# TensorE's expert slots as a loop of four, with the fetched rows copied into four fixed places

## The chip, the cores and the metric

The kernel runs on one core of a Trainium2 chip. The metric is the device time of one execution in microseconds. Before the change it is 665.12 us (median of 3 runs, 658.35 to 666.52). The profiled execution is a fourth one, with a time of its own, 665.84 us.

## The reference, cut to what matters

A decoder layer on 1024 tokens (4 sequences of 256) with 256 features: attention, a second block with experts picked by token number, and a third block with attention and a mixture of experts. The change touches the mixture alone:

```python
x2 = rmsnorm(hid, ln2_w).reshape(-1, h)            # 1024 x 256
logits = x2 @ gate_w.T                             # 16 experts
probs = softmax(logits)
top_w, top_i = top_k(probs, 4)                     # 4 experts for each token
top_w = top_w / sum(top_w)
gu = einsum('th,eih->tei', x2, w1)                 # w1: 16 x 352 x 256
g, u = (gu[..., :176], gu[..., 176:])
act = silu(g) * u
down = einsum('tei,ehi->teh', act, w2)             # w2: 16 x 256 x 176
routed = einsum('te,teh->th', wfull, down)         # wfull: the 4 weights of each token
shared = silu(sg) * su @ sh_down_w.T               # a dense part that all tokens pass
return hid + (routed + shared)
```

## The kernel before, in words

The program is written by hand: each engine has its own list of instructions, in the order in which its functions are called, and waits on semaphores for the others.

The mixture does not run all 16 experts on all 1024 tokens. It sorts the 4096 pairs of token and expert by expert and pads them to 47 **slots** of 128 rows; all rows of a slot go through one expert, whose number stands in the small tile `esl`. TensorE reads that number into a register with `value_load` (L1801) and addresses the weights `G` and `wd` with it. In the trace this is one `TENSOR_LOAD`, one `FUSED_REGOPS` and one `SEQ_ASSERT` of TensorE's sequencer.

The work on slot s, by engine:

- **GpSimd** fetches the slot's 128 rows of 1 KB from DRAM by an indirect DMA (`pool_gather`, L1536) into place s % 20 of a ring `RG`: 4 places in `xg`, 8 in `h`, 8 in `hT`. When the slot is done it scatters the 128 result rows to `yb` (`pool_scatter`, L1545). It issues 18 gathers first, then a scatter a slot and the other 29 gathers between the scatters of slots 0 to 37.
- **TensorE** transposes the fetched rows (`pe_turn`, L1731, two slots ahead of their use), multiplies them with the expert's gate and up weights in three passes of high and low parts (`pe_slot_gate_up`, through `matmul3`, L238), transposes the activation (`pe_slot_turn`, L1750) and multiplies with the down weights (`pe_slot_down`, L1762). In iteration s it does turn(s+2), gate_up(s), slot_turn(s-1), slot_down(s-2).
- **ScalarE** in iteration s: silu(s) (L1601), the high part of the turned rows of slot s+2 (`act_turned`, L1594), the result of slot s-2 out of PSUM (`act_slot_out`, L1611), and in some iterations a cast of weights (L1577) or a diagonal (L1620).
- **VectorE**: the turned activation (L1991), the product with the up half (L1985), the low part of the turned rows (L1978), and weights' low parts (L1525) in the first iterations.

In the trace iteration 2 of TensorE begins with its transposes at 511.17 us, iteration 42 at 632.83 us. All 47 iterations of TensorE are written out one after the other. Its waits compare semaphores with constants. The attention of the third block, earlier, is a loop on all engines (`run3`, L1339), so that the trace shows what a loop's own instructions take.

`esl[0:1, n:n + 1]` has a constant place in every written-out slot, and the ring's place of a slot is a constant too. In a loop the first becomes a register address, and the second must repeat after as many slots as the loop's body has.

Of the kernel before, what the change touches and what calls it, by code (L numbers as in the profile page):

```python
# [13 lines left out]
ALU = mybir.AluOpType  # L14
ACT = mybir.ActivationFunctionType
AX = mybir.AxisListType

P = 128
B, T, D = 4, 256, 256
N = B * T  # L20
NT = N // P
GT = NT // 2
KC = D // P
# [27 lines left out]
TAIL_E = {s: s + 8 for s in range(3, 8)}  # L51
EARLY_HIGH = {0: (1, 2), 1: (3,), 2: (4, 5, 6), 3: (7, 8, 9, 10)}
AHEAD = 3
RING = 20
FIRST = 18
SPREAD = 38
OUTS = 8
LANES = 8
PAD = 128
LAST = 3  # L60
KEPT_ROWS = SLOTS - LAST
PICK_AT, PICKS = 37, 3
FREE_FROM, SPENT = 32, 4
HEAD_WARM = (7, 6)
MASKED = -1.0e30
# [10 lines left out]
def decoder_kernel(nc, x_in, tok_in, ctxT_in, wqT_in, wkT_in, wvT_in, woT_in, vec_in, bo_in, ffn_qk_in, ffn_v_in, ffn_o_in,  # L76
                   gate_in, sh_in, gu_in, wd_in, ln2_in, cst_in, ident_in, tri_in, out):
    with ExitStack() as ctx:
# [1272 lines left out]
        with nc.sbuf_tensor("Gf", [P, E3, 2, KC * GW], F32) as Gf:  # L1351
# [64 lines left out]
        picked = [spent[:, j * N:(j + 1) * N] for j in range(LAST)]  # L1416
        yh, yl = (spent[:, (LAST + i) * N:(LAST + i) * N + LAST * D].rearrange("p (j d) -> p j d", d=D) for i in range(2))

        RG = [xg[:, i, :] for i in range(4)] + [h[:, i, :] for i in range(NT)] \
            + [hT[:, i // 4, i % 4 * D:(i % 4 + 1) * D] for i in range(NT)]  # L1420

        def fetched(s):
            return RG[s % RING] if s < KEPT_ROWS else xl[:, s - KEPT_ROWS, 0:D]

        x2d = nc.dram_tensor("x2d", [PAD + N, D], F32, kind="Internal").ap()
        x2w = nc.dram_tensor("x2w", [PAD + N, D + TOPK], F32, kind="Internal").ap()
# [25 lines left out]
        s_yk = [s for pair in zip(s_x, s_w1) for s in pair]  # L1452
        s_yl, s_wr, s_pk = s_castc, s_bo, s_vz
        s_yr = s_tid

        G_PS, U_PS, Y_PS = bank[0:2], bank[2:4], bank[6:8]
        LG_PS, PF_PS, LS_PS = (bank[1], bank[3]), bank[4], bank[5]
# [65 lines left out]
        def expert_low(eng, e, signal):  # L1523
            eng.wait_ge(s_gh, e + 1)
            eng.tensor_tensor(G[:, e, 1, :], Gf[:, e, 1, :], G[:, e, 0, :].bitcast(F32),  # L1525
                              ALU.subtract).then_inc(signal, 1)

        def pool_gather(pool, s):
            if s >= LANES:
                pool.wait_ge(s_ga[s % LANES], 16 * (s // LANES))  # L1530
            if s >= KEPT_ROWS:
                pool.wait_ge(s_xd, DONE + WEIGHED)
            elif s >= RING:
                pool.wait_ge(n4.tr, TURNED + s - RING + 1)
            rows, table = (xl[:, s - KEPT_ROWS, :], x2w[:, :]) if s >= KEPT_ROWS else (RG[s % RING], x2d[:, :])
            pool.indirect_dma_start(rows, None, table, bass.IndirectOffsetOnAxis(ap=tok[:, s:s + 1], axis=0))\  # L1536
                .then_inc(s_ga[s % LANES], 16)
# [36 lines left out]
        def act_expert_high(act, e):  # L1574
            group = next(i for i, es in enumerate(GROUPS) if e in es)
            act.wait_ge(s_g0[group], DONE + 16 * len(GROUPS[group]))
            act.activation(G[:, e, 0, :], Gf[:, e, 1, :], ACT.Copy).then_inc(s_gh, 1)  # L1577
# [6 lines left out]
        def act_silu(act, v):  # L1584
            act.wait_ge(s_gu3, v + 1)
            if v >= 2:
                act.wait_ge(s_am, v - 1)
            act.activation(gs[:, v % 2, :], G_PS[v % 2][:, :], ACT.Silu).then_inc(s_gs, 1)

        def act_turned(act, s):  # L1590
            act.wait_ge(n4.tr, TURNED + s + 1)
            if s >= 2:
                act.wait_ge(s_gu3, SHARES + s - 1)
            act.activation(xTh[:, s % 2, :, :], XT_PS[s % 2][:, 0:D].rearrange("p (q k) -> p q k", q=KC), ACT.Copy)\  # L1594
               .then_inc(n4.hh, 1)

        def act_slot_silu(act, s):
            act.wait_ge(s_gu3, SHARES + s + 1)
            if s >= 2:
                act.wait_ge(s_am, SHARES + s - 1)  # L1600
            act.activation(sg[:, s % 2, :], GS_PS[s % 2][:, 0:INNER], ACT.Silu).then_inc(s_gs, 1)  # L1601
# [27 lines left out]
        def act_moe(act):  # L1629
            for g in range(2):  # L1630
                act_hT4(act, g)
            for g in range(2):
                hT_scalar(act, n4, g, high=True)
            act.wait_ge(s_rt, 4)
            act.activation(pr[:, :, :], lg[:, :, :], ACT.Exp).then_inc(s_rx, 1)
            for v in range(2 * SC):
                act_silu(act, v)
                if v in (1, 2):
                    for k in range(2 * v - 2, 2 * v):
                        act_low(act, k)  # L1640
                for e in EARLY_HIGH.get(v, ()):
                    act_expert_high(act, e)
            act_turned(act, 0)
            act_turned(act, 1)
            for s in range(SLOTS + 2):
                if s < SLOTS:
                    act_slot_silu(act, s)
                if s + 2 < SLOTS:
                    act_turned(act, s + 2)
                if s >= 2:  # L1650
                    act_slot_out(act, s - 2)
                if s in TAIL_E:
                    act_expert_high(act, TAIL_E[s])
                if 10 <= s < 10 + 4 * TOPK:
                    act_diag(act, *divmod(s - 10, TOPK))
            for g in range(4):
                act.wait_ge(s_dn, SHARES + SLOTS + g + 1)
                act.activation(x[:, 2 * g + 1, :], SUM_PS[g][:, 0:D], ACT.Copy).then_inc(s_oe3, 1)
# [63 lines left out]
            mm.then_inc(s_pf, 1)  # L1722

        def pe_turn(pe, s):
            pe.wait_ge(s_ga[s % LANES], 16 * (s // LANES + 1))
            if s >= 2:
                pe.wait_ge(n4.hl, TURNED + s - 1)
            else:
                pe.wait_ge(s_gs, 2 * SC - 1 + s)
            for q in range(KC):  # L1730
                mm = pe.transpose(XT_PS[s % 2][:, q * P:(q + 1) * P], fetched(s)[:, q * P:(q + 1) * P], ident[:, :])  # L1731
            mm.then_inc(n4.tr, 1)
# [20 lines left out]
        def pe_slot_down(pe, s, e):  # L1753
            pe.wait_ge(s_at, s + 1)
            if s >= 2:
                pe.wait_ge(s_oe3, 2 * H3 + s - 1)
            else:
                pe.wait_ge(s_yx, ADDED)
            if s >= KEPT_ROWS + 2:
                pe.wait_ge(s_yl, 2 + s - 1 - KEPT_ROWS)  # L1760
            for c in range(2):
                mm = pe.matmul(YS_PS[s % 2][:, 0:D], aT[:, s % 2, c, :],  # L1762
                               wd[:, bass.ds(e, 1), c, :].rearrange("p a n -> p (a n)"), start=(c == 0), stop=(c == 1))
            mm.then_inc(s_dn, 1)

        def pe_zeros(pe, times, ps):
            for i in range(times):
                pe.matmul(ps[:, :], zb[:, 0:P], zb[:, :], start=True, stop=True, skip_group_check=True)

        def pe_moe(pe):  # L1770
# [24 lines left out]
            pe.wait_ge(s_rt, RT_ESL)  # L1795
            pe.wait_ge(s_sh, DONE + 16 * SC + 16)
            experts = {}
            for s in range(SLOTS + 2):
                for n in {0: (0, 1)}.get(s, (s + 1,)):
                    if n < SLOTS:  # L1800
                        experts[n] = pe.value_load(esl[0:1, n:n + 1], min_val=0, max_val=E3 - 1)  # L1801
                if s + 2 < SLOTS:
                    pe_turn(pe, s + 2)
                if s < SLOTS:
                    pe_slot_gate_up(pe, s, experts[s])
                if 0 < s <= SLOTS:
                    pe_slot_turn(pe, s - 1)
                if s >= 2:
                    pe_slot_down(pe, s - 2, experts[s - 2])
            pe.wait_ge(s_pk, NT + LAST * NT)  # L1810
            for g in range(4):
                pe.matmul(SUM_PS[g][:, 0:D], ident[:, :], x[:, 2 * g + 1, :], start=True, stop=False, skip_group_check=True)
# [570 lines left out]
```

## Time and profile before

| what | value |
|---|---|
| median of 3 runs | 665.12 us (658.35 to 666.52) |
| the profiled execution's own time | 665.84 us |
| its span, first to last instruction | 664.0 us |
| granted TensorE clock, mean of the span | 0.964 |
| TensorE's iterations 2 to 41 of the slots | 511.17 to 632.83 us |
| GpSimd's first 18 gathers | 481.63 to 504.89 us |

The time of an execution is its span and 1.84 us around it. Engines are named PE (TensorE), PEld (its loading of weights), DVE (VectorE), ACT (ScalarE), POOL (GpSimd). "remote" and "another core or an unknown queue" as the end of a wait mean that the profile found no instruction that had just ended and could have released it.

### The profile page before, as it was taken

How to read it: one execution, taken by the hardware profiler on the slowest of the kernel's cores; microseconds unless marked ns; L12 is line 12 of the kernel's file. 1: busy time of each engine (PE TensorE's matmuls, PEld its weight loads, DVE VectorE, ACT ScalarE, POOL GpSimd, SP SyncE). 2: the span in 40 equal slices, each digit the busy share in tenths (PEclk: the TensorE clock that was granted, in tenths of full speed). 3: DMA queues.
4: the chain of work that ended last, by engine and by line, in shares of the span. 5: the costliest groups of instructions: out<-in, count | busy, mean ns of one | idle time of the engine just before them, and what ended most of it. 6: DMA issues, size and time to landing. Idle time of an engine off the chain costs nothing.

```text
span 664.0 us, 13524 instructions
## 1 busy us (share of the span) xinstructions
PE 606.9 (91%) x4052; PEld 535.9 (81%) x4061; DVE 449.8 (68%) x1189; ACT 355.0 (53%) x1124; POOL 310.4 (47%) x397
## 2 busy tenths in 40 slices
PE   8789888999989999999999999979995798789798
PEld 5567667899779999999999999978884696678687
DVE  5685888878667777777877777767873563233465
ACT  2567878444566565756566666645521444333240
POOL 7888887101743333343433333352073565555530
PEclk9799999999999999999999999999996899789799
DMA  5998930290000202020202020506635522223318
GB/s 174 222 141 209 158 37 1 60 342 2 1 0 1 65 1 63 0 63 0 63 0 63 0 63 0 170 1 153 181 87 167 134 80 80 81 72 80 80 59 306
DMA packets 34657, 57.49 MB, mean 87 GB/s; under 512 B 5499, under 2 KB 22651, under 8 KB 34523
## 3 DMA queue, kind: packets, MB, share of 16 engines
q1 hardware_dynamic: 29187, 44.31, 25.1%
q0 software_dynamic: 4368, 11.94, 6.1%
q10 hardware_dynamic: 1056, 0.66, 0.5%
q8 instruction: 25, 0.41, 0.3%
q14 instruction: 21, 0.17, 0.1%
HBM read 40.49 MB, written 17.58 MB: 87 GB/s over the span
## 4 chain that ended last, share of the span: by engine, by line
PE 72%; DVE 7%; another core or an unknown queue 6%; POOL 5%; issue 4%; ACT 3%; DMA 1%; ACTq 0%; SPq 0%; DVEq 0%; POOLq 0%
PE bank L238 45%; PE bank L1762 6%; PE bank L1146 3%; PE bank L1231 2%; PE bank L1138 2%; PE bank L1750 2%; PE bank L509 2%; POOL p L630 2%; PE bank L1687 1%; PE bank L1731 1%; PE bank L525 1%; DMA x<-in 1%; PE bank L1828 1%; PE bank L492 1%
## 5 line engine op out<-in xcount | busy, mean ns | idle before, releaser
L283 POOL TENSOR_TENSOR p_sb<-p_sb,prec 128x256 f32<-128x256 f32 (+1 forms) x128 | 62.4, 508 | 160.9 <-DVE prec L277 160.9
L1545 POOL DMA_INDIRECT yb<-acc,dst x44 | 43.9, 997 | 56.2 <-ACT acc L1611 44.4
L1991 DVE COPY hx<-bank 88x256 f32<-88x256 f32 x47 | 19.8, 421 | 72.1 <-remote 35.7
L620 ACT ACTIVATE p<-bank,nmax 128x256 f32<-128x256 f32 (+1 forms) x128 | 52.6, 425 | 20.3 <-DVE nmax L612 19.7
L630 POOL TENSOR_TENSOR p<-p,rec 128x512 f32<-128x512 f32 x48 | 50.2, 1054 | 16.8 <-DVE rec L625 16.5
L1762 PE MATMUL bank<-wd,hx 88*128 x188 | 53.4, 409 | 0.2 <-DVE G L2026 0.2
L238 PE MATMUL bank<-G,xTh 128*128 x188 | 53.5, 369 | 0.0
L238 PE MATMUL bank<-hTh,w3h 128*128 128x512 f32 x128 | 52.8, 413 | 0.0
L238 PE MATMUL bank<-hTh,w3l 128*128 128x512 f32 x128 | 50.5, 394 | 0.0
L238 PE MATMUL bank<-hTl,w3h 128*128 128x512 f32 x128 | 50.0, 391 | 0.0
L270 ACT ACTIVATE p_sb<-bank,nmax 128x256 f32<-128x256 f32 x64 | 30.5, 476 | 29.4 <-DVE nmax L263 29.4
L612 DVE TENSOR_REDUCE nmax<-bank 128x2 f32<-128x512 f32 (+1 forms) x48 | 32.7, 682 | 13.4 <-PE bank L495 7.7
L1601 ACT ACTIVATE hx<-bank 128x176 f32<-128x176 f32 x47 | 15.0, 318 | 48.8 <-PE bank L238 24.1
L1762 PEld LDWEIGHTS bank<-wd,hx 88*128 88x128 f32 x188 | 35.2, 209 | 4.3 <-issue 0.6
L238 PE MATMUL bank<-wo3h,ctxTh 128*128 128x256 f32 x128 | 38.3, 299 | 0.0
L238 PE MATMUL bank<-wv3h,hTh 128*128 128x256 f32 x128 | 37.0, 289 | 1.1 <-DVE q3l L1112 1.1
L509 PE MATMUL bank<-ident,p 128*128 128x128 f32 x192 | 30.6, 283 | 6.7 <-POOL p L630 5.7
L238 PE MATMUL bank<-wo3l,ctxTh 128*128 128x256 f32 x128 | 36.6, 286 | 0.0
L238 PE MATMUL bank<-wo3h,ctxTl 128*128 128x256 f32 x128 | 36.6, 286 | 0.0
L1750 PE MATMUL bank<-ident,hx 128*88 128x128 f32 x94 | 20.3, 301 | 17.6 <-DVE hx L1985 14.8
L1611 ACT ACTIVATE acc<-bank 128x256 f32<-128x256 f32 x44 | 17.0, 387 | 36.0 <-PE bank L1762 27.5
L238 PE MATMUL bank<-wv3l,hTh 128*128 128x256 f32 x128 | 35.5, 277 | 0.0
(282 smaller groups left out, 2108.1 us busy)
## 6 DMA issues: line engine op xcount, KB each, us to landing
Gf<-in SPq DMA_DIRECT2D x16, 352.0 KB, 4.6
qk<-staged SPq DMA_DIRECT2D x36, 128.0 KB, 6.3
staged<-qk SPq DMA_DIRECT2D x8, 512.0 KB, 8.9
w<-in SPq DMA_DIRECT2D x16, 256.0 KB, 3.1
yb<-zb SPq DMA_DIRECT2D x1, 4096.0 KB
wd<-in SPq DMA_DIRECT2D x1, 2816.0 KB
wv<-in SPq DMA_DIRECT2D x9, 256.0 KB, 3.6
wo<-in SPq DMA_DIRECT2D x9, 256.0 KB, 2.7
```

What stands on the lines that cost most here:

```text
L238: mm = pe.matmul(out, lhs[a], rhs[b], start=(start and i == 0), stop=(stop and i == 2), skip_group_check=check)
L270: act.activation(p_sb[:, k, 0:256], S_PS[k][:, 0:256], ACT.Exp, bias=nmax[:, k, 0:1], accum_out=sums[0]).then_inc(u.ex, 1)
L283: pool.tensor_tensor(p, p, r.to_broadcast(p.shape), ALU.mult).then_inc(u.pn, 1)
L509: mm = pe.transpose(ps[:, (k * job.keys // P + kb) * P:(k * job.keys // P + kb + 1) * P], job.probs(n % 2)[:, k, kb * P:(kb + 1) * P], ide ...
L612: dve.tensor_reduce(nmax1[:, n % 2, job.stats], job.scores(), AX.X, ALU.max, negate=True).then_inc(job.nm, 1)
L620: act.activation(job.probs(n % 2)[:, k, :], job.scores()[:, k, :], ACT.Exp, bias=nmax1[:, n % 2, i:i + 1], accum_out=sums1[:, n % 2, i:i + ...
L630: pool.tensor_tensor(p, p, rec1[:, n % 2, job.stats].unsqueeze(2).to_broadcast(p.shape), ALU.mult)\
L1146: mm = pe.transpose(PT_PS[k][:, i * P:(i + 1) * P], p_sb[:, k, cols], ident[:, :])
L1545: pool.indirect_dma_start(yb[:, :], bass.IndirectOffsetOnAxis(ap=dst[:, s:s + 1], axis=0), ysb[:, s % OUTS, :], None)\
L1750: mm = pe.transpose(AT_PS[s % 2][0:DC, c * P:(c + 1) * P], amx[:, s % 2, c * DC:(c + 1) * DC], ident[:, :])
L1762: mm = pe.matmul(YS_PS[s % 2][:, 0:D], aT[:, s % 2, c, :], wd[:, bass.ds(e, 1), c, :].rearrange("p a n -> p (a n)"), start=(c == 0), stop= ...
L1991: dve.tensor_copy(aT[:, s % 2, :, :], AT_PS[s % 2][0:DC, 0:2 * P].rearrange("p (c k) -> p c k", c=2))\
```

## The change

TensorE's iterations 2 to 41 become a loop of 10 rounds of four slots (`pe_looped`). The numbers of both experts that a slot needs (its own, and that of the slot two before, for the down product) are read anew in each slot, at a register address. The waits in the loop compare with registers. Since the transposes must read from a place that repeats after four slots, ScalarE copies each fetched row tile from the ring into `xg`, place s % 4 (`act_staged`), and TensorE waits for the copy (`s_cp`, which is `s_ctx` reused) instead of the DMA. The ring loses `xg` and has 16 places; GpSimd waits for the copy 16 slots before where it waited for the transposes 20 slots before. The last signal of the weights' low parts is made larger, so that the loop's wait for it holds for all slots.

```diff
-RING = 20
+RING = 16
+LOOP_FROM, LOOP_TO = 2, 42
...
-        RG = [xg[:, i, :] for i in range(4)] + [h[:, i, :] for i in range(NT)] \
+        RG = [h[:, i, :] for i in range(NT)] \
             + [hT[:, i // 4, i % 4 * D:(i % 4 + 1) * D] for i in range(NT)]
         def fetched(s):
-            return RG[s % RING] if s < KEPT_ROWS else xl[:, s - KEPT_ROWS, 0:D]
+            return xg[:, s % 4, :] if s < KEPT_ROWS else xl[:, s - KEPT_ROWS, 0:D]
...
+        s_cp = s_ctx
...
-                pool.wait_ge(n4.tr, TURNED + s - RING + 1)
+                pool.wait_ge(s_cp, DONE + s - RING + 1)
...
+        def act_staged(act, s):
+            act.wait_ge(s_ga[s % LANES], 16 * (s // LANES + 1))
+            if s >= 4:
+                act.wait_ge(n4.tr, TURNED + s - 3)
+            act.activation(xg[:, s % 4, :], RG[s % RING], ACT.Copy).then_inc(s_cp, 1)
...
             for v in range(2 * SC):
+                if v == 2 * SC - 1:
+                    for s in range(2):
+                        act_staged(act, s)
                 act_silu(act, v)
...
+            for s in range(2, 4):
+                act_staged(act, s)
             act_turned(act, 0)
             act_turned(act, 1)
             for s in range(SLOTS + 2):
...
                 if s >= 2:
                     act_slot_out(act, s - 2)
+                if s + 4 < KEPT_ROWS:
+                    act_staged(act, s + 4)
...
         def pe_turn(pe, s):
-            pe.wait_ge(s_ga[s % LANES], 16 * (s // LANES + 1))
+            if s < KEPT_ROWS:
+                pe.wait_ge(s_cp, DONE + s + 1)
+            else:
+                pe.wait_ge(s_ga[s % LANES], 16 * (s // LANES + 1))
...
+        def pe_looped(pe, s, j):
+            gate, down = (pe.value_load(esl[0:1, bass.ds(n, 1)], min_val=0, max_val=E3 - 1) for n in (s, s - 2))
+            pe.wait_ge(s_cp, DONE + s + 3)
+            pe.wait_ge(n4.hl, TURNED + s + 1)
+            for q in range(KC):
+                mm = pe.transpose(XT_PS[j % 2][:, q * P:(q + 1) * P], xg[:, j, q * P:(q + 1) * P], ident[:, :])
+            mm.then_inc(n4.tr, 1)
+            pe.wait_ge(s_am, SHARES + s - 1)
+            pe.wait_ge(s_gld, s + 1)
+            for q in range(KC):
...
+            pe.wait_ge(s_am, SHARES + s)
+            pe.wait_ge(s_at, s - 1)
...
+            pe.wait_ge(s_oe3, 2 * H3 + s - 3)
...
+            pe.wait_ge(s_yx, ADDED)
+            with pe.Fori(0, (LOOP_TO - LOOP_FROM) // 4) as i:
+                for j in range(4):
+                    pe_looped(pe, 4 * i + (LOOP_FROM + j), j)
+            for n in (LOOP_TO - 2, LOOP_TO - 1, LOOP_TO):
+                experts[n] = pe.value_load(esl[0:1, n:n + 1], min_val=0, max_val=E3 - 1)
+            for s in range(LOOP_TO, SLOTS + 2):
```

TensorE, the head of one slot in the middle of the stage, before. `ISA` rows are register arithmetic and the bound's assertion; waits that are an instruction of their own are not shown as rows:

```order
L1801 TENSOR_LOAD esl
L1801 ISA x2
L1731 MATMUL bank<-ident,h 128x128 [waits n4_hl,s_ga6]
L1731 MATMUL bank<-ident,h 128x128
L238 ISA [waits s_gld,s_am,n4_hl]
L238 MATMUL bank<-G,xTh 128x352
```

The same place in the loop's second slot:

```order
L1786 ISA
L1786 TENSOR_LOAD esl
L1786 ISA x3
L1786 TENSOR_LOAD esl
L1786 ISA x2
L1787 REGISTER_ALU
L1790 MATMUL bank<-ident,xg 128x128 [waits n4_hl,s_ctx]
L1790 MATMUL bank<-ident,xg 128x128
L1793 REGISTER_ALU [waits s_am]
L239 ISA [waits s_gld]
L239 MATMUL bank<-G,xTh 128x352
```

A second load with its arithmetic and assertion has come in, the addresses of both are worked out, and one register addition stands ahead of each kind of wait. Two more additions (L1799, L1804) come later in the slot. The matmuls are the same and in the same order. Counted in the built program, the sequencer's own instructions are 13 in a slot before (1 load, 7 FUSED_REGOPS, 1 assertion, 4 waits), and in the loop's four slots together 80: 8 loads, 38 FUSED_REGOPS, 8 assertions, 19 additions, 6 waits, 1 branch. After the loop four loads stand in a row where one stood.

ScalarE, iteration 4 of the slots, after the change:

```order
L1609 ACTIVATE hx<-bank 128x176 [waits s_am,s_gu3]
L1596 ACTIVATE xTh<-bank 128x256 [waits s_gu3,n4_tr]
L1619 ACTIVATE acc<-bank 128x256 [waits s_dn]
L1603 ACTIVATE xg<-hT 128x256 [waits n4_tr,s_ga0]
L1579 ACTIVATE G<-Gf 128x704 [waits s_st30]
```

The fourth row is new: a copy behind the result of slot s-2 and ahead of the cast. Nothing else moves on ScalarE.

## Rows read from the trace of the kernel before

**Rows 1.** Windows: length, busy us (count) by engine, then TensorE clock, DMA share, GB/s.
```profile
core 0: us, PE busy (x) PEld busy (x) DVE busy (x) ACT busy (x) POOL busy (x), PEclk, DMA share, GB/s
76.00:80.00 4.00, 3.02 (x30) 2.02 (x30) 3.08 (x9) 3.94 (x18) 3.36 (x4) 1.00 1.11 151
510.90:632.80 121.90, 104.27 (x563) 91.31 (x562) 52.95 (x148) 45.56 (x142) 69.12 (x68) 0.89 0.31 92
604.10:607.90 3.80, 3.80 (x24) 3.32 (x23) 2.12 (x6) 2.12 (x7) 1.96 (x2) 1.00 0.26 69
```
**Rows 2.** Chain of waits from 495 to 645: start, us, what.
```profile
497.03 10.48 another core or an unknown queue
...
618.27 5.68 another core or an unknown queue
```
**Rows 3.** Timeline of TensorE, one undisturbed slot: start, us, instruction.
```profile
538.25 0.38 PE L1750 MATMUL bank<-ident,hx 128*88 128x128 f32 x2
538.47 1.03 PE L1762 MATMUL bank<-wd,hx 88*128 x4
539.34 0.38 PE L1731 MATMUL bank<-ident,hT 128*128 128x128 f32 x2
...
540.52 0.27 PE L1750 MATMUL bank<-ident,hx 128*88 128x128 f32 x1
```
**Rows 4.** Waits from 511 to 633: who, for whom, total us, times, longest.
```profile
DVE hx L1991 <- remote: 35.7, 8, 6.2
...
ACT hx L1601 <- remote: 19.5, 5, 5.3
```
**Rows 5.** Timeline of GpSimd, 582 to 593.1.
```profile
582.72 0.97 POOL L1545 DMA_INDIRECT yb<-acc,dst  x1 [1.30 <-ACT acc L1611]
583.99 0.99 POOL L1536 DMA_INDIRECT hT<-x2d,tok  x1 [0.30 <-issue]
...
589.47 0.99 POOL L1536 DMA_INDIRECT hT<-x2d,tok  x1 [0.30 <-issue]
593.02 0.98 POOL L1545 DMA_INDIRECT yb<-acc,dst  x1 [2.56 <-ACT acc L1611]
```
**Rows 6.** Timelines of VectorE and of ScalarE, the same stretch.
```profile
591.44 0.42 DVE L1991 COPY hx<-bank 88x256 f32<-88x256 f32 x1 [4.90 <-remote]
...
591.40 0.32 ACT L1601 ACTIVATE hx<-bank 128x176 f32<-128x176 f32 x1 [3.97 <-remote]
...
591.88 0.39 ACT L1611 ACTIVATE acc<-bank 128x256 f32<-128x256 f32 x1
```
**Rows 7.** Lines of TensorE's sequencer: ns min/median/max, first and last start.
```profile
L1801 PEldq TENSOR_LOAD <-esl x3: 297/300/310, 604.1 to 607.8; - x3
L1801 PEldq FUSED_REGOPS  x2: 151/151/151, 604.4 to 606.3; - x2
L1801 PEldq SEQ_ASSERT  x2: 18/18/18, 604.7 to 606.5; - x2
...
L1762 PEldq FUSED_REGOPS  x4: 46/46/46, 605.7 to 607.7; - x4
...
L1748 PEldq EVENT_SEMAPHORE  x2: 51/51/51, 605.5 to 607.4; - x2
...
L1801 PEldq TENSOR_LOAD <-esl x40: 295/302/556, 512.5 to 630.8; - x40
...
L1339 PEldq ALU_OP  x6: 32/32/32, 245.0 to 415.8; - x6
L1339 PEldq COMPARE_BRANCH  x6: 83/215/238, 245.1 to 415.9; - x6
```
**Rows 8.** DMA queues (packets, MB, share), 250 to 400, then 511 to 633.
```profile
q1 hardware_dynamic: 2880, 5.24, 11.3%
issues: line engine op xcount, KB each, median us to landing
...
q8 instruction: 7, 0.11, 0.4%
```

More of the change, by code:

```diff
@@ L1525, in expert_low @@
             eng.tensor_tensor(G[:, e, 1, :], Gf[:, e, 1, :], G[:, e, 0, :].bitcast(F32),
-                              ALU.subtract).then_inc(signal, 1)
+                              ALU.subtract).then_inc(signal, 1 if e < E3 - 1 else SLOTS - E3 + 1)
         def pool_gather(pool, s):
@@ L1764, in pe_slot_down @@
             mm.then_inc(s_dn, 1)
+        def pe_looped(pe, s, j):
[8 more added lines that the diff above has]
+            for q in range(KC):
+                cols = slice(q * GW, (q + 1) * GW)
+                rhs = [G[:, bass.ds(gate, 1), i, cols].rearrange("p a n -> p (a n)") for i in range(2)]
+                mm = matmul3(pe, GS_PS[j % 2][:, 0:GW], (xTh[:, j % 2, q, :], xTl[:, j % 2, q, :]), rhs, q == 0, q == KC - 1)
+            mm.then_inc(s_gu3, 1)
+            pe.wait_ge(s_am, SHARES + s)
+            pe.wait_ge(s_at, s - 1)
+            for c in range(2):
+                mm = pe.transpose(AT_PS[(j + 1) % 2][0:DC, c * P:(c + 1) * P], amx[:, (j + 1) % 2, c * DC:(c + 1) * DC], ident[:, :])
+            mm.then_inc(s_ta, 1)
+            pe.wait_ge(s_oe3, 2 * H3 + s - 3)
+            for c in range(2):
+                mm = pe.matmul(YS_PS[j % 2][:, 0:D], aT[:, j % 2, c, :],
+                               wd[:, bass.ds(down, 1), c, :].rearrange("p a n -> p (a n)"), start=(c == 0), stop=(c == 1))
+            mm.then_inc(s_dn, 1)
         def pe_zeros(pe, times, ps):
@@ L1797, in pe_moe @@
             experts = {}
-            for s in range(SLOTS + 2):
+            for s in range(LOOP_FROM):
                 for n in {0: (0, 1)}.get(s, (s + 1,)):
@@ L1803, in pe_moe @@
                     pe_turn(pe, s + 2)
+                pe_slot_gate_up(pe, s, experts[s])
+                if s > 0:
+                    pe_slot_turn(pe, s - 1)
+            pe.wait_ge(s_yx, ADDED)
[5 more added lines that the diff above has]
+            for s in range(LOOP_TO, SLOTS + 2):
+                if s + 1 < SLOTS:
+                    experts[s + 1] = pe.value_load(esl[0:1, s + 1:s + 2], min_val=0, max_val=E3 - 1)
+                if s + 2 < SLOTS:
+                    pe_turn(pe, s + 2)
                 if s < SLOTS:
                     pe_slot_gate_up(pe, s, experts[s])
-                if 0 < s <= SLOTS:
+                if s <= SLOTS:
                     pe_slot_turn(pe, s - 1)
-                if s >= 2:
-                    pe_slot_down(pe, s - 2, experts[s - 2])
+                pe_slot_down(pe, s - 2, experts[s - 2])
             pe.wait_ge(s_pk, NT + LAST * NT)
```

## The prediction

> **What bounds the kernel now.** I read the windows first, then the chain of waits, then timelines, last the lines of the sequencer. The change touches TensorE's iterations 2 to 41, 511.17 to 632.83 us: 121.7 us for 40 slots, 3.04 us a slot. In that stretch TensorE is busy 104 of 122 us and its granted clock is 0.89 of 2.4 GHz [rows 1]. An undisturbed slot is shorter: from its first L1750 at 538.25 to the next slot's at 540.52 it is 2.27 us, with the array never idle [rows 3]. Forty such slots are 90.8 us, so 30.9 us are lost, to standing still and to a clock at 1.2 GHz after it has stood.
>
> What TensorE stands for: VectorE's copy L1991 waits 35.7 us in 8 waits and ScalarE's L1601 19.5 us in 5 for something the profile calls remote [rows 4]. Both need only signals of TensorE's matmuls. One case in detail: VectorE idles 4.90 us until 591.44 and ScalarE 3.97 us until 591.40, and both go on within 0.04 us of each other, although the matmuls they need were long done [rows 6]. So TensorE's signals arrive late, all together. GpSimd issued indirect DMAs with 0.30 us between most of them from 583.99 to 590.46, and the burst's end comes 0.9 us before the release [rows 5]. The first and longest piece of this kind, 10.48 us from 497.03 [rows 2], ends soon after the 18 gathers, which end at 504.89. That the lateness comes from GpSimd's back-to-back issuing is a reading of coincidences. At 2.27 us a slot GpSimd has no slack: 1.76 DMAs a slot (40 scatters and about 29 gathers in 40 slots, at 0.98 and 0.30 us each, from the last two digits of [rows 5]) are 2.25 us.
>
> A second limit lies just under the first. Between 604.1 and 607.8 TensorE's sequencer does two whole slots, load to load, while it catches up: 1.85 us a slot [rows 7]. The array needs 2.27 us, so the sequencer now has 0.42 us to spare and its work is hidden by the array's.
>
 Loads go up to 556 ns [rows 7]; I allow 0.06 us a slot for these and take 3.0 us. The cover of 0.42 us is used up by the 1.1 us that are added: TensorE's sequencer becomes the bound, and the array is idle 0.7 us of each slot. Forty slots are 120.0 us. This replaces the 121.7 us of before, which was made of 90.8 us of array and 30.9 us of lateness.
>
> **Entry and exit.** Behind the loop three more loads stand in a row, each 300 + 151 + 18 + 3 times 69 ns, 0.68 us: 2.0 us with the array idle. The first round's registers and the move of the wait for `s_yx`: 0.3 us.
>
> **Late signals in the loop.** With a slot of 3.0 us GpSimd's 2.25 us leave it 0.7 us idle in each, so bursts of two DMAs take the place of bursts of six. Bounds: nothing, and the whole 30.9 us of before. I take 2 us, near the lower end, because two DMAs with a gap are nearer to the rows without lateness (the whole stretch 604.1 to 607.9 is at full pace with 1.96 us of GpSimd in 3.8 [rows 1]). More slack helps too: a signal for the product that transposes wait for may now be some 0.7 us later without anyone standing.
>
> **ScalarE's copies.** 40 of the 44 lie in the stretch. A copy of 128x256 out of PSUM takes 0.39 us [rows 6]; from SBUF the price is not shown, I bound it by 0.32 (L1601, smaller) and 0.8 us (twice). ScalarE is busy 45.6 of 122 us [rows 1]; with 16 to 32 us more it is at most 0.65 busy. It is queued behind the result of slot s-2 and ahead of the cast and silu(s+1); silu(s+1) is due only after the next slot's loads and gate product, over 2 us later. Cost on the path: 0. The copies 0 and 1 stand ahead of the last shared silu in a long idle time of ScalarE; 2 and 3 delay the first turned rows by up to 0.8 us, beside TensorE's last shared down product. A copy could stall ScalarE if its row had not landed. Row 43 is gathered behind scatter 32 and copied in iteration 39, five slots on; with copy 43 the last, the margin is some 10 us. Cost 0.
>
> **GpSimd's ring.** Gathers 16 and 17 wait for copies 0 and 1, which are done before the tenth gather. A later gather d waits for copy d-16; its place behind scatter s has d-16 at most s+2 while copies to s+5 are done. No wait comes in. SyncE's queue is unchanged. VectorE's is too, but for one larger signal.
>
> **Instruction fetch.** The written-out slots cause 7 instruction packets of 16 KB on queue 8 in 122 us, with 0.4% of the 16 engines [rows 8], thus some 1.1 us each, ahead of use. No stop of TensorE that I found starts with one, so that dropping them gains 0. Between 250 and 400 us, with four turns of the attention's loop, no packet of that kind is there at all [rows 8]: a loop stays loaded. I charge 0 for a turn beyond the branch. The Trainium skill (Runtime: NRT & Kernel Launch, Instruction fetch mechanics) says that a taken branch out of the two-page window has to fetch its target first, and recommends unrolling. By that rule ten turns would each stop TensorE; in the attention's loop the trace does not agree.
>
> **Sum.** 665.84 (the profiled execution) - 121.7 + 120.0 + 2.0 + 0.3 + 2.0 = 668.4 us. The profiled execution is 0.7 us above the median of 665.12, so I forecast 668 us. A measurement of this kernel, with runs 1.2% apart, can tell about 2% from no change: 651.8 and 678.4 us are the limits.
>
> **Rivals.**
> 1. *The late signals stay.* If what delays them is TensorE's own stream of instructions together with GpSimd's DMAs, the loop has more of the first (the 20 of the sequencer to the 13) and the same DMAs. For it: the releases a little off the bursts' ends. Against: the spells of 604 to 608. Lateness of 12 us or more decides; the middle of the price is half to four fifths of 30.9 us on top of the loop's 122.3, 680 to 690 us, slower. Chance 0.19.
> 2. *The clock falls.* An array that is idle 0.7 of 3.0 us could be given 1.2 GHz. The slot would then be array-bound, near twice 2.27, and full activity would raise the clock again; a quarter of the slots so is 10 times 1.5 us, 15 us: 681 us. Against: from 76 to 80 us TensorE is busy 3.02 of 4 us with the clock at 1.00 [rows 1]. Chance 0.04.
> 3. *Each turn fetches.* 10 times 1.1 us for a packet [rows 8] and about as much again for asking and restarting: 11 to 20 us, 679 to 688 us. This is the mechanism of the skill's rule cited above. Chance 0.03.
> 4. *The sequencer is cheaper than its sum.* If additions and addresses run in the shadow of handing over matmuls, a slot nears 2.5 us and with no lateness the loop is 100 us: 646 to 650 us, faster. For it: the 69 ns contain such handing over. Against: the same price fits every kind of row in the catch-up. It decides below 2.6 us a slot. Chance 0.13.
> 5. *The loop is not entered as such* or changes nothing of TensorE's pace: 2.27 us with the old lateness, 666 us. Its order of instructions speaks against it. Chance 0.02.
>
> **How the numbers follow.** The forecast has 0.59, and its own range is 655 to 678 us: 2.75 us a slot and no lateness below, 3.1 us and some 8 us of lateness above. To hold eight in ten the range takes in the lower part of rivals 1 to 3: 654 to 684 us. Faster by over 2%: 0.13 (rival 4). Slower by over 2%: 0.26 (rivals 1 to 3). Within: 0.61.
>
> **What would show it.** Right: loads of L1786 with a round of 11.7 to 12.1 us for four slots; TensorE busy about 0.76 in the loop; its idle time ended by nothing on other engines; GpSimd idle in every slot; clock 1.00; few remote waits on L1991's and L1601's successors; the 10 us wait at 497 still there. Wrong: gaps of 4 us as before in the loop (rival 1), clock 0.5 (rival 2), packets of queue 8 in the loop (rival 3), rounds under 10.4 us (rival 4). I would be wrong on ScalarE if its copies waited for gathers.

## The result, and the profile of the changed kernel

The changed kernel takes 666.22 us (median of 42 runs, 664.28 to 673.05). The kernel before, run beside it, takes 662.72 us (42 runs, 657.73 to 666.52); the 665.12 us that the prediction stood against came from three of these. The ratio is 1.0066, with a 95% interval of 1.005 to 1.0083: slower by 0.7%, which lies within 2%. The forecast was 668 us. The profiled execution took 668.91 us, its span is 666.9 us against 664.0 before, and the granted clock of the span 0.982 against 0.964. Between the medians of 42 the change is 3.5 us. The lines have moved: the loads in the loop are L1786, its transposes of fetched rows L1790, of the activation L1802, its down product L1806; ScalarE's new copy is L1603, its slot silu L1609, VectorE's copy of the turned activation L2048.

The sequencer's instructions come first: engine, instruction and count, then ns min/median/max, first and last start.

```profile
L1786 PEldq TENSOR_LOAD <-esl x80: 294/300/528, 512.6 to 630.8; - x80
...
L1856 PEldq TENSOR_LOAD <-esl x3: 295/304/313, 633.1 to 634.4; - x3
...
L1852 PEldq COMPARE_BRANCH  x10: 76/208/225, 524.4 to 633.0; - x10
```

The loop runs from its first load at 512.6 to the first load behind it at 633.1: 120.5 us, 12.05 us a round of four slots. Then the windows of the loop and of the ten microseconds ahead of it (columns as in [rows 1]):

```profile
512.60:633.10 120.50, 101.08 (x560) 80.44 (x558) 52.93 (x146) 58.19 (x179) 66.26 (x68) 1.00 0.33 94
501.00:511.00 10.00, 5.70 (x16) 4.51 (x17) 3.43 (x6) 1.86 (x5) 1.89 (x2) 0.50 0.17 45
```

Where [rows 1] had 0.89, the clock in the loop is 1.00, and TensorE is busy 101 of 120.5 us. The waits from 512 to 640 us, which answer to [rows 4] (who, for whom, total us, times, longest):

```profile
PEld bank L1790 <- issue: 23.4, 31, 1.5
...
PEld bank L1790 <- DVE xTl L2035: 11.0, 9, 1.2
DVE hx L2048 <- remote: 8.3, 2, 4.2
```

Of the 35.7 us in 8 remote waits of VectorE two waits are left, 8.3 us, and none of ScalarE's 19.5. TensorE's transposes L1790 stand 23.4 us in 31 waits for "issue", which no engine ends: the sequencer has not got to them. The long late signal ahead of the slots is still there. ScalarE's timeline:

```profile
490.23 0.60 ACT L1590 ACTIVATE gs<-bank 128x512 f32<-128x512 f32 x1 [1.17 <-issue]
490.73 0.71 ACT L1603 ACTIVATE xg<-h 128x256 f32<-128x256 f32 x2
504.56 0.60 ACT L1590 ACTIVATE gs<-bank 128x512 f32<-128x512 f32 x1 [13.12 <-remote]
505.05 0.71 ACT L1603 ACTIVATE xg<-h 128x256 f32<-128x256 f32 x2
```

Before ([rows 2], the piece from 497.03), this last silu of the shared expert ran at 496.16 and the late signal caught the operation behind it, 10.51 us until 507.54. Now it catches the silu itself. Of the 13.12 us some 9.9 are lateness: the last matmul that this silu needs ends at 494.68.

```profile
494.29 0.39 PE L239 MATMUL bank<-hTh,wsl 128*128 128x512 f32 x1
```

GpSimd's 18 gathers run from 480.26 to 503.24; the silu goes on 1.3 us later. What hangs on it (the last shared down product and most of the first slot, up to 511.2) then runs at half clock, as the second window shows. The loop's end, in TensorE's timeline:

```profile
633.19 1.03 PE L1806 MATMUL bank<-wd,hx 88*128 x4
635.80 0.41 PE L1749 MATMUL bank<-ident,xl 128*128 128x128 f32 x2 [1.59 <-issue]
```

The transposes of iteration 42 start at 635.80, before at 632.83. These 2.97 us are the span's 2.9. They come out as follows: the loop's first load at 512.6 is 1.43 us later than iteration 2's transposes at 511.17; the loop takes 120.5; from 633.1 to 635.80 are 2.7 us. The sum is 124.63 us in place of 121.66.

### The profile page after: what moved, and what is told of

Same layout as the page of the kernel before. It is cut to its first block, busy times and chain, and to the rows that moved or that the text cites. A ratio compares the mean times of both kernels' runs of the same rounds, so it can differ in the third digit from the quotient of the medians.

```text
span 666.9 us, 13905 instructions
## 1 busy us (share of the span) xinstructions
PE 606.0 (91%) x4052; PEld 526.2 (79%) x4062; DVE 449.6 (67%) x1189; ACT 369.5 (55%) x1168; POOL 307.3 (46%) x397
## 4 chain that ended last, share of the span: by engine, by line
PE 71%; DVE 9%; issue 9%; POOL 5%; ACT 3%; DMA 1%; another core or an unknown queue 1%; ACTq 0%; SPq 0%; DVEq 0%; POOLq 0%
PE bank L239 46%; PE bank L1147 3%; PE bank L1702 2%; PE bank L1790 2%; PE bank L1232 2%; PE bank L1139 2%; PE bank L510 2%; PE bank L1806 2%; POOL p L631 2%; DVE xTl L2035 1%; DVE hx L2042 1%; PE bank L526 1%; PE bank L1802 1%; DMA x<-in 1%; PE bank L1885 1%
## 5 line engine op out<-in xcount | busy, mean ns | idle before, releaser
L2048 DVE COPY hx<-bank 88x256 f32<-88x256 f32 x47 | 19.8, 421 | 73.4 <-PE bank L1802 35.5
L239 PE MATMUL bank<-G,xTh 128*128 x188 | 51.0, 353 | 0.0
L1609 ACT ACTIVATE hx<-bank 128x176 f32<-128x176 f32 x47 | 14.9, 316 | 51.0 <-PE bank L239 47.3
L1806 PE MATMUL bank<-wd,hx 88*128 x160 | 41.2, 379 | 0.0
L1538 POOL DMA_INDIRECT h<-x2d,tok x24 | 23.9, 997 | 30.9 <-DVE dst L1995 23.9
L239 PE MATMUL bank<-wv3h,hTl 128*128 128x256 f32 x128 | 35.4, 277 | 0.0
L1790 PEld LDWEIGHTS bank<-ident,xg 128*128 128x128 f32 x80 | 8.0, 140 | 34.4 <-issue 23.4
```

The source lines that it names most:

```text
L239: mm = pe.matmul(out, lhs[a], rhs[b], start=(start and i == 0), stop=(stop and i == 2), skip_group_check=check)
L1790: mm = pe.transpose(XT_PS[j % 2][:, q * P:(q + 1) * P], xg[:, j, q * P:(q + 1) * P], ident[:, :])
L1806: mm = pe.matmul(YS_PS[j % 2][:, 0:D], aT[:, j % 2, c, :], wd[:, bass.ds(down, 1), c, :].rearrange("p a n -> p (a n)"), start=(c == 0), st ...
```

## The experiments

All times are medians, each with the kernel before run beside it on the same chip. The first four runs share a median of before of 663.73 us, the next four 663.06, the last three 660.56.

### The copies and the ring alone

The loop is written out again; the copies, the waits for them and the ring of 16 stay.

```diff
-            for s in range(LOOP_FROM):
+            for s in range(SLOTS + 2):
...
-            with pe.Fori(0, (LOOP_TO - LOOP_FROM) // 4) as i:
-                for j in range(4):
-                    pe_looped(pe, 4 * i + (LOOP_FROM + j), j)
...
+                if s >= 2:
+                    pe_slot_down(pe, s - 2, experts[s - 2])
```

> The changed kernel with TensorE's slots written out again; the copies by ScalarE and the ring of 16 stay. Theory (the loop's pace is the sequencer's work; the late signals come from GpSimd issuing back to back at 2.27 us a slot): undisturbed slots of 2.27 us come back and with them remote waits of 25 us or more in VectorE and ScalarE; iterations 2 to 41 take 112 to 125 us; ratio to the kernel before 0.99 to 1.01. Rival (copies or ring cost something): slots of 3 us without remote waits, or a ratio above 1.01.

663.91 us, ratio 0.9997 (0.9963 to 1.003). The late signals are back:

```profile
DVE hx L2035 <- remote: 27.7, 7, 5.3
```

The copies and the ring cost nothing that can be measured, as the prediction had it. It is the loop that removes most late signals and takes their place.

### A cheaper loop

The third and fourth slot of a round take the register of the first and second for their down product: six loads a round.

```diff
-            gate, down = (pe.value_load(esl[0:1, bass.ds(n, 1)], min_val=0, max_val=E3 - 1) for n in (s, s - 2))
+            gate = pe.value_load(esl[0:1, bass.ds(s, 1)], min_val=0, max_val=E3 - 1)
+            kept[j] = gate
+            down = kept[j - 2] if j >= 2 else pe.value_load(esl[0:1, bass.ds(s - 2, 1)], min_val=0, max_val=E3 - 1)
```

> The changed kernel, but the third and fourth slot of each round take the expert numbers for the down product from the registers of the first and second: 6 loads a round instead of 8. Theory (sequencer bound): a load with its arithmetic, assertion and address is 0.64 to 0.74 us, so a round is 10.5 to 10.8 us instead of 12.0 and the loop 106 to 109 us; total 12 to 15 us less than the changed kernel if no late signals come back, 650 to 655 us; up to 5 us of lateness since GpSimd's 2.25 us now fill more of the slot. Rival (VectorE's chain of copy, product and low part, or another engine, sets the pace): a gain of under 5 us.

667.88 us, ratio 1.0067 (1.0045 to 1.0089): a miss. The loads of three rounds came at the pace expected, 10.4 to 10.8 us; the other rounds took 11.6 to 13.6, and the late signals were back. The loads of the first nine rounds, then the waits from 505 to 640 us:

```profile
L1786 PEldq TENSOR_LOAD <-esl x37: 297/302/535, 509.1 to 618.1; - x37
```

```profile
DVE hx L2051 <- remote: 28.4, 7, 5.5
```

The nine rounds from 509.1 to 618.1 are 12.1 us each, just as with eight loads. The sequencer's relief is real, but something else sets the same pace.

### The kernel before with more sequencer work

```diff
+                        if 3 <= n < 43:
+                            pe.value_load(esl[0:1, n:n + 1], min_val=0, max_val=E3 - 1)
```

> The kernel before, written out, with a second load of the expert number in slots 3 to 42, of which nothing is made. The sequencer needs 1.85 + 0.64 = 2.5 us a slot, the array 2.27. Theory: the pace of undisturbed slots becomes 2.5 us, and the late signals shrink, since GpSimd gets some air: iterations 2 to 41 in 102 to 120 us, total 645 to 663 us, not slower than before. Rival (lateness has nothing to do with the pace): 9 us are added to 121.7, total 672 to 675 us.

661.76 us, ratio 0.9957 (0.9928 to 0.9986). Undisturbed slots took 2.5 to 2.6 us instead of 2.27 and the whole was not slower; VectorE still waited 31.5 us in 8 waits for late signals.

```profile
DVE hx L1993 <- remote: 31.5, 8, 5.2
```

A slot of the kernel before can thus be made some 0.3 us longer for nothing.

### The kernel before without its gathers in the slots

The gathers of slots 20 to 43 are left out, with the waits for them. The slots then work on older rows; what TensorE has to do stays the same.

```diff
         def pool_gather(pool, s):
+            if RING <= s < KEPT_ROWS:
+                return
```

> The kernel before without the gathers of slots 20 to 43: these slots work on rows that lie in the ring, so the result is another one. GpSimd has 1.3 us of DMAs in a slot of 2.27. Theory (GpSimd issuing back to back makes TensorE's signals late): remote waits in the slots all but vanish, iterations 2 to 41 take 91 to 96 us, total 634 to 641 us; the 10 us wait behind the first 18 gathers stays. Rival (TensorE's own stream of instructions, or its fetching of instructions, delays its signals): the remote waits stay above 25 us and the total above 655 us.

640.65 us, ratio 0.9614 (0.956 to 0.9668). The window from the first scatter to the 39th (38 slots):

```profile
516.00:606.60 90.60, 87.79 (x530) 79.60 (x529) 48.16 (x136) 44.82 (x135) 43.42 (x43) 0.98 0.24 71
```

That is 2.38 us a slot with TensorE busy 0.97 of it. One remote wait of VectorE is left from 512 to 625 us:

```profile
DVE hx L1997 <- remote: 3.6, 1, 3.6
```

The late signals in the slots hang on GpSimd's gathers.

### Is it the DMAs or a busy GpSimd?

In the kernel before each of these gathers is replaced by one elementwise operation of GpSimd in SBUF.

```diff
+            if RING <= s < KEPT_ROWS:
...
+                pool.tensor_scalar(prod[:, 0:D], prod[:, D:2 * D], cst[:, C_ROW:C_ROW + 1],
+                                   cst[:, C_VAL:C_VAL + 1], ALU.subtract, ALU.mult).then_inc(s_pad, 1)
+                return
```

> The kernel before, with each gather of slots 20 to 42 replaced by one elementwise operation of GpSimd in SBUF of about 1.2 us (128x256, fp32, into a scratch buffer), so that GpSimd is about as busy as with the gathers and in the same order, but issues no DMA for them; the rows of those slots are wrong ones. Theory A (it is the issuing of DMAs that makes TensorE's signals late): remote waits in the slots as few as without the gathers (DVE under 8 us, ScalarE under 8), 637 to 646 us. Theory B (it is GpSimd being busy, or its order, by which the others wait): remote waits or waits on GpSimd as in the kernel before, 656 to 664 us.

642.25 us, ratio 0.9673 (0.9624 to 0.9721). First the window from the first scatter to the 39th, then VectorE's late signals in the waits from 505 to 640 us:

```profile
515.90:607.90 92.00, 87.40 (x536) 79.36 (x534) 48.26 (x137) 45.42 (x137) 78.25 (x67) 0.99 0.24 72
```

```profile
DVE hx L2003 <- remote: 5.6, 1, 5.6
```

GpSimd has its 67 operations as before and is busy 78 of 92 us, more than the 68 of 116 us before, and all but one of VectorE's late signals are gone. Theory A holds: it is the DMAs, not GpSimd's being busy. This run takes away a gather's issue and its transfer together, so it does not say which of the two it is. Transfers that SyncE has issued do not bring the lateness: in the changed kernel's loop, 512.6 to 633.1 us, the DMA engines are busiest in the first 9 us (a digit is the busy share in tenths of a slice of 3 us), there almost only with SyncE's transfers, and the first remote wait of VectorE ends at 553.91.

```profile
DMA  9996231222122212221232121212142314232323
```

### The loop, and the cheaper loop, without gathers

The gathers of slots 16 to 43 are left out in the changed kernel, and in the loop with six loads, by the same edit as above with that kernel's RING of 16.

> The changed kernel without the gathers of slots 16 to 42: GpSimd issues only the first sixteen and the last ones and the scatters, and ScalarE copies what lies in the ring's places, so the rows of those slots are wrong ones. Theory (the loop is bound by TensorE's sequencer alone): rounds stay at 11.9 to 12.1 us, the first load of the loop comes up to 3 us earlier for two gathers fewer in the burst; 661 to 667 us. Rival (late signals still cost the loop something): rounds of 11.0 to 11.6 us, 645 to 658.

> The loop with six instead of eight value loads a round (the third and the fourth slot of a round take the weight index of their down product from the first and the second) and also without the gathers of slots 16 to 42, whose rows are wrong ones. Theory (with 6 loads a round the sequencer would allow 10.5 us, and late signals under GpSimd's DMA issues gave that back): all ten rounds at 10.4 to 11.0 us, 106 us for the loop instead of about 120, remote waits in the slots gone; 648 to 656 us. Rival (the rounds of 11.6 to 13.6 us of the run with the gathers have another cause, in the loop itself): 662 to 668.

662.33 us (ratio 0.9994, 0.9966 to 1.0022) and 652.87 us (0.9851, 0.9799 to 0.9902). The loads of the rounds, of the loop and of the cheaper loop (this from its second round on):

```profile
L1792 PEldq TENSOR_LOAD <-esl x73: 295/302/520, 506.9 to 615.1; - x73
```

```profile
L1792 PEldq TENSOR_LOAD <-esl x33: 297/302/311, 518.3 to 604.1; - x33
```

Nine rounds in 108.2 us are 12.0 each: the changed loop's pace is its sequencer's alone. Eight rounds in 85.8 us are 10.7 each: this is what the cheaper loop can do, and what the gathers took from it. Its first and last round took 11.7 and 12.3 us, longer than expected; in the last a late signal is left (3.9 us of VectorE).

### A shorter burst ahead of the slots

```diff
-FIRST = 18
+FIRST = 12
```

> The changed kernel with 12 instead of 18 gathers issued back to back ahead of the slots (the other six join those spread over the slots). Theory (signals of TensorE come late while GpSimd issues DMAs one behind another): the burst ends some 7.5 us earlier (near 495.7 instead of 503.2), so the last shared silu's wait of 13.1 us on a late signal shrinks by 5 to 8 us and the loop's first load comes 4 to 8 us earlier; in the loop GpSimd has 73 DMAs at 1.28 us in 40 slots, 2.3 of the 3.0 us a slot, so the rounds stay at 12.0 to 12.2 us. Median 657 to 663 us. Rival 1 (the wait at the head has another cause than the length of the burst): head as in the changed kernel, 664 to 668. Rival 2 (the six gathers more in the loop bring late signals back there): rounds of 12.5 to 14 us, 666 to 674.

668.16 us, ratio 1.0083 (1.0056 to 1.0109). The theory's gain and rival 2 were both seen. The burst ended at 496.35, the last shared silu waited 4.83 us instead of 13.12 and ran at 495.37, and the loop began at 501.9 instead of 512.6. Then the rounds rose to 12.8 us on average and took it back. First the loads of its first nine rounds, then the window from the first scatter to the 39th:

```profile
L1786 PEldq TENSOR_LOAD <-esl x73: 101/300/453, 501.9 to 617.3; - x73
```

```profile
507.20:631.20 124.00, 100.85 (x538) 78.58 (x537) 48.96 (x136) 54.97 (x173) 73.55 (x74) 0.99 0.29 84
```

VectorE's late signals from 512 to 625 us:

```profile
DVE hx L2048 <- remote: 31.1, 7, 5.3
```

From the first scatter to the 39th GpSimd issued 73 DMAs in 124.0 us (the window's 74th is the 39th scatter), 1.70 us each. The same count in the other kernels that have all their gathers gives nearly the same number, whatever TensorE does:

| kernel | first to 39th scatter, us | DMAs | us each | us a slot |
|---|---|---|---|---|
| before | 115.9 | 67 | 1.73 | 3.05 |
| changed | 114.6 | 67 | 1.71 | 3.02 |
| copies and ring alone | 116.8 | 67 | 1.74 | 3.07 |
| six loads a round | 115.3 | 67 | 1.72 | 3.03 |
| before, second load | 114.1 | 67 | 1.70 | 3.00 |
| 12 gathers first | 124.0 | 73 | 1.70 | 3.26 |

GpSimd itself needs 0.98 and 0.30 us for one. The changed kernel's row is no test of this number, since its rounds are 12.0 us without the gathers too, and five of the six rows have the same count. So a new theory, still to be tested: once the slots run, about 1.72 us for each of GpSimd's DMAs is the least time the slots can take, because TensorE's signals are late in proportion.

### Three tests of the price of a DMA

The first leaves out every second gather of slots 20 to 43 in the kernel before, the second every second one of slots 16 to 43 in the loop with six loads, the third adds twelve to the changed kernel:

```diff
+            if RING <= s < KEPT_ROWS and s % 2:
+                return
```

```diff
+            if twice(s):
...
+                pool.indirect_dma_start(prod[:, i * D:(i + 1) * D], None, table, bass.IndirectOffsetOnAxis(ap=tok[:, s:s + 1], axis=0))\
+                    .then_inc(s_ga[s % LANES], 16)
```

> The kernel before without every second gather of slots 20 to 43 (the twelve odd ones; the rows of those slots are wrong ones). In each run with all its gathers so far, written out or as a loop, GpSimd's DMAs from the first scatter to the 39th come to 1.70 to 1.74 us apiece, though each takes GpSimd only 1.27 us, and this sets 3.0 us a slot. Theory (a price of 1.72 us a DMA once the slots run, whatever TensorE's sequencer does): 55 instead of 67 DMAs in that stretch are 94.6 us, 2.49 us a slot instead of 3.05, 21 us less; 640 to 647 us. Rival (each left-out gather takes away its share of the gain of 22 to 25 us that leaving out all of them gave): 650 to 654 us.

> The loop with six value loads a round, without every second gather of slots 16 to 43 (the fourteen odd ones; the rows of those slots are wrong ones). Theory: 1.72 us for each of some 55 DMAs allow 2.49 us a slot, less than the 2.67 us that the sequencer needs, so the rounds stay at 10.7 us as without any of these gathers: 651 to 656 us. Rival (late signals grow with each gather): rounds of 11.3 us on average, 657 to 662 us.

> The changed kernel with twelve more DMAs in the slots: behind the gathers of the even slots 20 to 42 the same rows are fetched once more, into a scratch buffer that nobody reads. Theory (1.72 us a DMA): 79 DMAs between the first scatter and the 39th are 136 us, 3.58 us a slot instead of 3.02, late signals of TensorE in the loop, rounds of 14 us: 683 to 691 us. Rival (GpSimd issues a DMA in 1.27 us, so 79 need 100 of the 115 us and the loop's slack of 0.7 us a slot takes them): rounds of 12.0 to 12.3 us, 665 to 669 us.

639.83 us (ratio 0.9684, 0.9624 to 0.9744), 652.96 us (0.9886, 0.9832 to 0.994) and 682.84 us (1.0365, 1.0299 to 1.0431). Their windows from the first scatter to the 39th, each of its own kernel:

```profile
514.40:606.30 91.90, 88.09 (x530) 79.08 (x529) 48.47 (x136) 43.95 (x135) 56.77 (x55) 0.99 0.32 91
```

```profile
515.30:617.40 102.10, 92.37 (x536) 77.92 (x535) 48.38 (x136) 55.88 (x172) 53.81 (x54) 1.00 0.26 78
```

```profile
515.50:646.00 130.50, 105.43 (x528) 84.38 (x527) 48.58 (x136) 54.66 (x172) 81.20 (x79) 0.91 0.31 85
```

With half the gathers gone the kernel before runs at 2.42 us a slot, next to its array's 2.38 of the run without any: the other twelve gathers cost next to nothing, with 9.8 us of VectorE's late signals left. The cheaper loop keeps its rounds of 10.5 to 10.7 us (2.69 us a slot): the same. With twelve more the DMAs take 1.65 us each, 3.44 us a slot; in that window 130.5 us stand against the changed kernel's 114.6, although GpSimd is busy only 81 of 130.5 us. VectorE's remote waits from 505 to 640 us, of the first and the third:

```profile
DVE hx L1997 <- remote: 9.8, 3, 3.5
```

```profile
DVE hx L2060 <- remote: 38.5, 9, 7.1
```

The rivals (a gain in proportion to the gathers left out; slack that takes the additional ones) are out. The theory's figure was a little high at both ends: 94.6 us were expected for the first window and 91.9 came, 135.9 for the third and 130.5 came. Nor is 1.7 us the price of one DMA more or less. From 67 to 55 DMAs the kernel before gained 24.0 us, 2.0 each, although the array takes over as the bound there; from 67 to 79 the changed kernel lost 15.9 us, 1.33 each, which is close to GpSimd's own 1.28. So 1.7 us is an average over a stretch with 67 to 79 DMAs.

So all these runs fit if the slots take the longest of three times: the array's 2.3 to 2.4 us a slot, the sequencer's (1.85 written out, 3.0 in this loop, 2.67 in the cheaper one) and some 1.7 us for each DMA. Before, the third was the bound; in the changed kernel the second and the third are nearly equal, 3.01 and 67/38 times 1.72 = 3.03.

What stays open is why: that TensorE's signals are late and that GpSimd's DMAs cause it is shown; the path on which they are held, and why the average is 1.7 us, are not. The count is not separated from the bunching either. With a pause of over 0.36 us taken as a break, the longest unbroken run of DMAs between the first and the 39th scatter is 4 in the changed kernel, 11 before, 16 in the cheaper loop and 19 with twelve more. No run kept the count and changed only the pauses. A version that beats both kernels did not come out of it: it would need fewer DMAs of GpSimd in the slots.

## Why the prediction was right, and where it was not

**The loop's sequencer.** 120.0 us were forecast for 40 slots, 120.5 measured. The run without gathers confirms that the rounds of 12.0 us are the sequencer's own. The array was idle in each slot as forecast. Part of this is luck: the instructions' prices add up to 11.8 us a round, 2% under the measured 12.0, and the allowance of 0.06 us a slot for long loads closed the gap, though long loads account for half of it only (the 80 loads last 0.316 us on average against the 0.302 in the sum). TensorE is busy 0.84 of the window where I had 0.76, the quotient of 2.27 and 3.0; why its busy time is longer than 2.27 us a slot is open (the profile models the matmuls' ends).

The forecast that nothing on other engines would end the array's idle time missed. The transposes' idle times are not all ended by "issue": 32 of them, 22.9 us against 28.9 in 46, are put down to VectorE's part L2035. That it is not VectorE that holds the loop the cheaper loop shows, with the same work of VectorE at 10.7 us a round without the gathers. For ScalarE's copies they stood 2.0 us, in 2 waits.

**Late signals.** 2 us were allowed in the loop. Two are left, VectorE's waits of 4.1 us each until 553.91 and 578.37, in the rounds from 548.8 and 573.2 that took 12.6 and 12.4 us instead of 12.0: about 1 us. The cause was read from coincidences and called so; the runs without gathers and with elementwise work in their place bear it out. Bursts of two did take the place of long ones, as forecast; a piece of GpSimd's timeline in the changed kernel:

```profile
560.29 0.98 POOL L1547 DMA_INDIRECT yb<-acc,dst  x1 [0.90 <-issue]
561.58 0.98 POOL L1538 DMA_INDIRECT hT<-x2d,tok  x1 [0.31 <-issue]
563.35 0.98 POOL L1547 DMA_INDIRECT yb<-acc,dst  x1 [0.79 <-issue]
```

That GpSimd's idle 0.7 us in each slot is enough for it does not hold as it stands: the twelve DMAs more had room in that idle time and brought the lateness back. The 2 us were chosen between two bounds and not worked out. That they were nearly right is in part luck, since six DMAs more in the loop brought 31.1 us of VectorE's late signals. A slip in the prediction changes little: its 69 DMAs in 40 slots are 1.73 a slot and 2.21 us, not 1.76 and 2.25.

**Entry.** This is the term that was mis-sized: 0.3 us forecast, 1.43 measured, because the late signal ahead of the slots lasted 13.12 us instead of 10.51 and held the last shared silu. The prediction left the head as it was. What the head costs differs from one execution to the next with the operation that is caught: in the profiles of the cheaper loop and of the run with more DMAs, whose heads are the changed kernel's word for word, the silu passed and the operation behind it was held, and their loops began at 509.1 and 509.7; in the cheaper loop with half its gathers and with the slots written out the silu was held again. So the 1.43 us may belong to the profiled execution alone, which at 668.91 us is 2.7 above the changed kernel's median. The copies ahead of the silu are not needed for its being held: with the second load in the kernel before, which has no copies, it waited 8.14 us for a late signal. Whether they add to it was not tried.

**Exit.** 2.0 us of idle array were forecast for the three loads, and 1.59 of idle are seen before the next transposes. Counted from the first of these loads to the transposes, as the loop's 120.5 us are counted, the exit is 2.7 us.

**Sum.** From iteration 2's transposes to iteration 42's 124.3 us were forecast (120.0, 2.0, 0.3 and 2.0) and 124.6 came; the loop with its lateness took 1.5 us less (120.5 against 122.0), the entry 1.1 more and the exit 0.7 more, and these nearly cancel. The profiled executions moved by 3.1 us (665.84 to 668.91), where the forecast had 2.6. The median came out 1.8 us under the forecast: the profiled execution before stood 3.1 us above the median of 42 runs, not 0.7 as the three had said.

**Copies, ring, fetch, clock.** The copies and the ring cost nothing that can be measured (the run with these alone). ScalarE is busy 12.6 us more in the loop (58.2 against 45.6); the lower bound of the prediction should have been 40 times 0.32, 12.8 us, not 16. The clock in the loop is 1.00, against rival 2. In the stretch 512.6 to 633.1 the DMA queues show this for instructions:

```profile
q8 instruction: 1, 0.02, 0.1%
```

One packet in ten turns, where the slots written out had seven, with 0.208 us for a branch: rival 3 is out. The Trainium skill (Runtime: NRT & Kernel Launch, Instruction fetch mechanics) has a taken branch wait for a fetch where its target lies outside the two-page window. The prediction passed over this condition when it let each of ten turns stop by that rule, and its finding that the attention's loop goes against the rule does not follow. With one packet in nine turns back, the trace shows no fetch at each turn, and it does not go against the rule. Rival 4 is out (rounds of 12.05, not under 10.4), and the cheaper loop shows that even so it would have gained nothing: rival 4 left out that the DMAs set the same 3.0 us. Rival 1 did not come, but only just: six DMAs more in the loop brought late signals back, with rounds of 12.8 us.

## What to carry to other kernels

Before a stage is made faster, count what every engine does in it and look whether pace divided by some count stays the same through the kernel's variants; here it was 1.7 us on average for each of GpSimd's indirect DMAs, and two quite different programs for TensorE ended at the same 3.0 us a slot. List the instructions that a loop adds to a sequencer and price them from rows: 20 in place of 13 a slot gave the loop's pace to 2% before any allowance. When a change removes one wait and brings nothing, take away the suspected cause alone, without the change: that run showed the 23 us that the slots could give.

## What the runs showed of the hardware

- While GpSimd issues indirect DMAs one behind another, completion signals of TensorE's matmuls reach the other engines late, by some 10 us at most in the profile of the changed kernel: the matmul ends at 494.68, ScalarE goes on at 504.56, 1.3 us behind a burst of 18 gathers. A burst does not hold every signal to its end. In the cheaper loop's profile, with 18 gathers until 503.81, the same silu ran at 496.50 and only the next signal was held, until 506.50:

```profile
496.50 0.60 ACT L1590 ACTIVATE gs<-bank 128x512 f32<-128x512 f32 x1 [6.23 <-issue]
...
506.50 0.38 ACT L1596 ACTIVATE xTh<-bank 128x256 fp32r<-128x256 f32 x1 [8.52 <-remote]
```

- An elementwise operation of GpSimd in the place of a slot's gather has no such effect: 642.25 against 663.06 us.
- Once the slots run the average is 1.65 to 1.74 us a DMA in the seven kernels with all gathers or more, against 1.28 us from one issue to the next. In the changed kernel the sequencer alone would give the same pace.
- The branch back costs 0.208 us, and ten turns of a body of four slots bring one instruction packet.
